# Attention scores in fixed pairs of PSUM banks, a shorter routing chain, and 64 idle products ahead of the first unit

## The edit

- The six banks of scores are addressed singly. The first block of a unit is always in banks 0 and 1, the second in banks 2 and 3. Side jobs take one bank, 4 and 5 in turn; a maximum takes both.
- To fit one bank, q and k are projected, copied and split apart; normalisation goes in four jobs of half the width instead of two, the transpose back in two instead of one. The side jobs stand at other places in the list, and batch 0 has its maxima later (units 2 to 7 instead of 0 to 3).
- q and k have semaphores of their own. The first unit waits for `k2s` and `qs` alone; batch 0's `ks` is loaded only after these have landed.
- After the opening jobs, TensorE issues 64 products of the bf16 identity with a repeated identity (128 rows, 512 columns) into the accumulator banks, which nobody reads, and then waits for the first loads.
- Some GpSimd work of the opening (`scales` of the last two groups, the factors of the residual) moves behind units 4, 7 and 9.
- Routing: tiles of an expert by integer masking instead of a comparison with 32 steps; the copies `hot` and `tot` and several small steps go; the lane of a token by masking instead of a sum over `reached`; the product with the tile number goes to GpSimd; `atlane` is made by two wide operations of 16 tiles each instead of 32 of one tile. The product of places starts when the first half is there, not after the first four tiles.

```diff
-LOADED = 16 * 4
+LOADED = 16 * 2
...
+    opening = [("feat", 0, 0, 0), ("kweight", 0, 0, 0), ("turn", 0, 0, 0), ("k2weight", 0, 0, 0), ("proj", 0, 0, 0),
+               ("proj", 0, 1, 0), ("turn", 1, 0, 0), ("proj", 0, 2, 0), ("proj", 1, 0, 0), ("proj", 1, 1, 0),
+               ("proj", 1, 2, 0), ("v", 0, 0, 0)]
+    jobs = [(*job, k % 6) for k, job in enumerate(opening)]
+    side = [4]
+
+    def extra(kind, b, n):
+        jobs.append((kind, b, n, 0, side[0]))
+        side[0] = 9 - side[0]
+
     for b in range(B):
-        before, after, ahead = b > 0, b + 1 < B, b + 2 < B
+        behind, after, ahead = b > 0, b + 1 < B, b + 2 < B
         for n in range(UNITS):
-            jobs += [("unit", b, n, 0), ("unit", b, n, 1)]
-            if b == 0 and n < 4:
-                jobs += [("max", 0, 2 * n, 0), ("max", 0, 2 * n + 1, 0)]
-            if n == (0 if before else 4):
-                jobs.append(("negmax", b, 0, 0))
-            if n == 0 and ahead:
-                jobs.append(("turn", b + 2, 0, 0))
-            if n in (1, 3) and before:
-                jobs.append(("norm", b - 1, n // 2, 0))
-            if n == 2 and ahead:
-                jobs.append(("qk", b + 2, 0, 0))
-            if n == 4 and ahead:
-                jobs.append(("k2", b + 2, 0, 0))
-            if n == 5 and before:
-                jobs.append(("back", b - 1, 0, 0))
-            if n == 6 and after:
-                jobs.append(("v", b + 1, 0, 0))
-            if n == 7 and before:
-                jobs.append(("out", b - 1, 0, 0))
+            jobs += [("unit", b, n, 0, 0), ("unit", b, n, 1, 2)]
+            late = 0 if behind else 1
+            if n == 0 and behind:
+                extra("negmax", b, 0)
+            if n == late and ahead:
+                extra("turn", b + 2, 0)
+            if n in (1, 3) and behind:
+                for half in range(2):
+                    extra("norm", b - 1, n - 1 + half)
+            if n == 2 + late and ahead:
+                extra("proj", b + 2, 0)
+                extra("proj", b + 2, 1)
+            if n == 4 + late:
+                if ahead:
+                    extra("proj", b + 2, 2)
+                if after:
+                    extra("v", b + 1, 0)
+            if n == 5 and behind:
+                extra("back", b - 1, 0)
+                extra("back", b - 1, 1)
+            if n == 7 and behind:
+                extra("out", b - 1, 0)
+            if b == 0 and 2 <= n < 8:
+                jobs += [("max", 0, m, 0, 4) for m in ((n - 2,) if n < 6 else (2 * n - 8, 2 * n - 7))]
+            if b == 0 and n == 8:
+                extra("negmax", 0, 0)
             if n >= 8 and after:
-                jobs.append(("max", b + 1, n - 8, 0))
-    jobs += [("norm", B - 1, 0, 0), ("norm", B - 1, 1, 0), ("back", B - 1, 0, 0), ("out", B - 1, 0, 0)]
-    return [(*job, k % SLOTSC) for k, job in enumerate(jobs)]
+                jobs.append(("max", b + 1, n - 8, 0, 4))
+    for kind, count in (("norm", 4), ("back", 2), ("out", 1)):
+        for n in range(count):
+            extra(kind, B - 1, n)
+    return jobs
...
+    AWAKE = 64
...
-        sc = ctx.enter_context(nc.psum_tensor("scores", [P, SLOTSC, 1024], F32))
+        sc = ctx.enter_context(nc.psum_tensor("scores", [P, 6, T], F32))
...
+            def store_all(b):
                 for n in range(2):
+                    sp.wait_ge(part1_s, 3 * b + n + 1)
                     store(b, n, 0)
-                sp.wait_ge(qk_split, b + 1)
-                for n in range(2):
+                    sp.wait_ge(parts_s, 3 * b + n + 1)
...
+            store_all(0)
+            sp.wait_ge(stored[0], SPLIT)
+            load_k2(0)
+            load_q(0)
+            sp.wait_ge(k2_loaded[0], LOADED)
+            sp.wait_ge(q_loaded[0], LOADED)
             sp.wait_ge(pads_s, 1)
-            for b in range(2):
-                store_qk(b)
-                store_k2(b)
-                sp.wait_ge(stored[b], SPLIT)
-                load_k2(b)
-                load_qk(b)
-                if b == 0:
-                    sp.wait_ge(qk_loaded[0], LOADED)
+            load_k(0)
+            sp.wait_ge(k_loaded[0], LOADED)
+            store_all(1)
+            sp.wait_ge(stored[1], SPLIT)
+            load_k2(1)
+            load_q(1)
+            sp.wait_ge(pads_s, 2)
+            load_k(1)
...
-                if kind == "qk":
-                    dve.wait_ge(qk1_s, b + 1)
-                    src = ps.rearrange("p (n t) -> p n t", n=2)
-                    ch.link(V.tensor_tensor(rem[:, 0:2], src, parts[:, u, 0:2, 0, :], ALU.subtract))
-                    V.sem_inc(qkrem_s, 1)
-                    ch.link(V.tensor_copy(parts[:, u, 0:2, 1, :], rem[:, 0:2]))
-                    V.tensor_tensor(parts[:, u, 0:2, 2, :], rem[:, 0:2], parts[:, u, 0:2, 1, :], ALU.subtract)\
-                        .then_inc(qk_split, 1)
-                if kind == "k2":
-                    dve.wait_ge(k21_s, b + 1)
-                    ch.link(V.tensor_tensor(rem[:, 2], ps[:, 0:T], parts[:, u, 2, 0, :], ALU.subtract))
-                    V.sem_inc(k2rem_s, 1)
-                    ch.link(V.tensor_copy(parts[:, u, 2, 1, :], rem[:, 2]))
-                    V.tensor_tensor(parts[:, u, 2, 2, :], rem[:, 2], parts[:, u, 2, 1, :], ALU.subtract)\
-                        .then_inc(k2_split, 1)
...
+                    dve.wait_ge(part1_s, 3 * b + n + 1)
+                    ch.link(V.tensor_tensor(rem[:, n], ps, parts[:, u, n, 0, :], ALU.subtract))
+                    V.sem_inc(rest_s, 1)
+                    ch.link(V.tensor_copy(parts[:, u, n, 1, :], rem[:, n]))
+                    V.tensor_tensor(parts[:, u, n, 2, :], rem[:, n], parts[:, u, n, 1, :], ALU.subtract)\
+                        .then_inc(parts_s, 1)
...
-                    dve.wait_ge(njob, 2 * b + n + 1)
+                    dve.wait_ge(njob, 4 * b + n + 1)
                     s = ps.rearrange("p (h r) -> p h r", r=SUM)
-                    ch.link(V.tensor_scalar(den[:], s[:, :, HD], EPS_LIN if n == 0 else 0.0, None, ALU.add))
-                    ch.link(V.reciprocal(rden[:], den[:]))
-                    V.tensor_tensor(ytok[:, n].rearrange("p t (h d) -> p (t h) d", d=HD), s[:, :, 0:HD],
-                                    rden[:].unsqueeze(2).broadcast_to([P, TPB * H, HD]), ALU.mult).then_inc(normed, 1)
+                    g, half_t = n % 2, TPB // 2
+                    ch.link(V.tensor_scalar(den[:, g], s[:, :, HD], EPS_LIN if n < 2 else 0.0, None, ALU.add))
+                    ch.link(V.reciprocal(rden[:, g], den[:, g]))
+                    V.tensor_tensor(ytok[:, n // 2, half_t * g:half_t * g + half_t].rearrange("p t (h d) -> p (t h) d", d=HD),
+                                    s[:, :, 0:HD], rden[:, g].unsqueeze(2).broadcast_to([P, half_t * H, HD]),
+                                    ALU.mult).then_inc(normed, 1)
...
-            free = [None] * SLOTSC
-
-            def take(slot, reader, value):
-                if free[slot]:
-                    pe.wait_ge(*free[slot])
+            free = [None] * 6
+
+            def take(bank, banks, reader, value):
+                for used in {free[k] for k in range(bank, bank + banks)} - {None}:
+                    pe.wait_ge(*used)
                     pe.sem_inc(pe_go, 1)
-                free[slot] = (reader, value)
+                free[bank:bank + banks] = [(reader, value)] * banks
...
+                    if (b, n, a) == (0, 0, 0):
+                        pe.wait_ge(const_s, 1)
+                        for k in range(AWAKE):
+                            nc.tensor.matmul(acc[:, k % 2, :], identb[:], identb[:].unsqueeze(1).broadcast_to([P, TPB, P]),
+                                             start=True, stop=True)
                     if a == 0 and n == 0:
-                        pe.wait_ge(qk_loaded[u], LOADED * (b // 2 + 1))
+                        pe.wait_ge(q_loaded[u], LOADED * (b // 2 + 1))
                         pe.sem_inc(pe_go, 1)
-                        pe.wait_ge(k2_loaded[u], LOADED // 2 * (b // 2 + 1))
+                        pe.wait_ge(k2_loaded[u], LOADED * (b // 2 + 1))
...
+            pool.wait_ge(tile_s, 1)
+            nc.gpsimd.tensor_tensor(intile[:, :, 0, :], intile[:, :, 2, :], tileno[:].unsqueeze(2).broadcast_to([P, NT, SLOTS]),
+                                    ALU.mult).then_inc(lane_s, 1)
...
-            pe.wait_ge(tile_s, 2)
-            pe.wait_ge(lane_s, 1)
+            pe.wait_ge(lane_s, 2)
             for t in range(NT):
-                if t % TPB == 0:
-                    pe.wait_ge(tile_s, 3 + t // TPB)
+                if t % HALVES == 0:
+                    pe.wait_ge(tile_s, 2 + t // HALVES)
...
-            ch.link(V.tensor_reduce(total[:], cand[:], AX.X, ALU.max))
-            ch.link(V.tensor_tensor(hot[:].rearrange("p e t -> p t e"), cand[:], total[:].unsqueeze(2).broadcast_to(wide),
-                                    ALU.is_equal))
```

(132 more changed lines are left out.)

116 lines of the change are left out of this document (47 added, 69 removed).

## The program it belongs to

```python
x = x + attn_a(layernorm(x))   # 16 heads of 8: rmsnorm, q, k, v; causal linear attention with
                               # quadratic features, softmax attention in a window of 64, @ Wout
x = x + ffn(layernorm(x))      # 8 experts, top 1 (same weights in both calls)
x = x + attn_b(layernorm(x))   # RWKV form, 3 projections, decaying sums over time
x = x + ffn(layernorm(x))

def ffn(x):
    route = softmax(x @ router_w + router_b)
    max_prob, max_ind = max(route), argmax(route)
    for e in range(8):
        a, g = split(x @ w1[e])
        out = where(max_ind == e, (silu(a) * g) @ w2[e], out)
    return out * max_prob
```

## The kernel as it stood

| what | value |
|---|---|
| profiled execution | 906.6 us, span 904.9 us, mean granted clock 0.885 |
| PE, DVE, ACT, POOL busy | 78%, 54%, 45%, 44% |
| attention | about 0 to 424 us |
| first ffn: norm and routing, experts | about 424 to 476, 476 to 604 us |
| second ffn: norm and routing | about 715 to 767 us |

### One profiled run, no edit

How to read it: one execution, slowest core, us unless ns; L and a number is a source line. 1 busy time by engine, 2 the same in 40 slices (tenths; PEclk the granted TensorE clock), 3 DMA queues, 4 the chain that set the end, 5 groups by cost and what they waited for, 6 DMA issues and landing times. The chain is left out here.

```text
span 904.9 us, 23409 instructions
## 1 busy us (share of the span) xinstructions
PE 705.3 (78%) x9043; PEld 495.8 (55%) x9043; DVE 492.2 (54%) x1104; ACT 407.9 (45%) x577; POOL 394.9 (44%) x646
## 2 busy tenths in 40 slices
PE   3178898988888889994827999960898472999994
PEld 2033445454545455544817999950444371899994
DVE  6964635454545442514594555533599658455552
ACT  1047666767676667781203333311665111333331
POOL 4665151514242424342205666621596410566662
PEclk9669999999999998998557999995899655899998
DMA  4876443534353432001972222204000315222220
GB/s 118 192 179 166 90 128 73 143 76 128 73 144 74 125 92 43 8 2 40 266 162 60 65 66 68 65 25 105 0 1 0 65 30 95 71 62 63 66 64 2
DMA packets 67499, 74.50 MB, mean 82 GB/s; under 512 B 11643, under 2 KB 60413, under 8 KB 65088
## 3 DMA queue, kind: packets, MB, share of 16 engines
q1 hardware_dynamic: 59856, 57.81, 26.7%
q0 software_dynamic: 6240, 14.93, 6.0%
q10 hardware_dynamic: 1296, 0.27, 0.2%
HBM read 40.63 MB, written 32.80 MB: 81 GB/s over the span
## 5 line engine op out<-in xcount | busy, mean ns | idle before, releaser
L447 ACT ACTIVATE prob<-scores 128x768 f32<-128x768 f32 (+1 forms) x192 | 164.8, 883 | 74.8 <-PE scores L588 73.7
L395 POOL TENSOR_SCALAR_AFFINE_SELECT prob<-prob 128x256 f32<-128x256 f32 x256 | 104.4, 424 | 213.4 <-ACT prob L447 211.6
L1122 PE MATMUL ffn_up<-ffn_xTs,ffn_w1c 128*128 128x128 f32 x1248 | 156.2, 279 | 0.9 <-DVE ffn_xTs L1093 0.9
L1122 PEld LDWEIGHTS ffn_up<-ffn_xTs,ffn_w1c 128*128 128x128 f32 x1248 | 149.4, 196 | 1.5 <-issue 1.5
L637 PE MATMUL acc<-prob,vpad 128*32 128x64 f32 (+4 forms) x3072 | 128.5, 297 | 11.4 <-issue 10.2
L1033 POOL DMA_INDIRECT ffn_xt<-ffn_xn_dram,tokens x78 | 76.4, 980 | 97.2 <-SPq L999 74.1
L1068 ACT ACTIVATE ffn_sa<-ffn_up 128x512 f32<-128x512 f32 x78 | 46.6, 597 | 156.8 <-PE ffn_up L1122 156.8
L558 DVE TENSOR_REDUCE mx<-scores 128x8 f32<-128x1024 f32 x64 | 77.9, 1223 | 64.1 <-PE scores L618 63.4
L1133 PE MATMUL ffn_y_ps<-w2s,ffn_hgT 128*128 x624 | 90.0, 287 | 4.1 <-DVE ffn_hgT L1104 2.0
L588 PE MATMUL scores<-qs,k2s 48*128 48x256 bf16 (+3 forms) x512 | 69.4, 311 | 30.3 <-DMA ks<-parts_dram 22.8
L1133 PEld LDWEIGHTS ffn_y_ps<-w2s,ffn_hgT 128*128 128x128 f32 x624 | 75.5, 191 | 22.0 <-issue 21.8
(11 more groups left out here) (221 smaller groups left out, 1106.0 us busy)
## 6 DMA issues: line engine op xcount, KB each, us to landing
parts_dram<-parts SPq DMA_DIRECT2D x144, 128.0 KB, 1.9
k2s<-parts_dram SPq DMA_DIRECT2D x16, 384.0 KB, 4.6
qs<-parts_dram SPq DMA_DIRECT2D x16, 384.0 KB, 4.5
ks<-parts_dram SPq DMA_DIRECT2D x16, 384.0 KB, 4.6
ffn_xn_dram<-xn SPq DMA_DIRECT2D x8, 516.0 KB, 9.3
ffn_xn_dram<-X SPq DMA_DIRECT2D x8, 512.0 KB, 9.8
w1s<-in_L_ffn_w_dram SPq DMA_DIRECT2D x8, 512.0 KB, 6.8
w2s<-in_L_ffn_w_dram SPq DMA_DIRECT2D x8, 256.0 KB, 7.2
```

Source lines behind the costliest of these rows:

```text
L395: sel = nc.gpsimd.affine_select(out=m, in_=m, compare_op=ALU.is_ge, fill=0.0, base=0, pattern=[[0, 2], [1, P]], channel_multiplier=-1)
L447: nc.scalar.activation(prob[:, n % RP, a, :].rearrange("p (h n) -> p h n", h=2)[:, :, 0:w], ps.rearrange("p (h n) -> p h n", h=2)[:, :, 0: ...
L1122: mm = nc.tensor.matmul(up[:, s % 2, a, P * k:P * k + P], w1c[:, s % 2, a, P * k:P * k + P], xT[:, s % R, :], start=True, stop=True)
```

## On the chip

Change in run time: -1.2%.

The changed kernel takes 897.85 us (median of four runs, 894.27 to 899.20) against 907.19 us before on the same chip: a ratio of 0.9884, 95% interval 0.9853 to 0.9915. It is faster by 9.3 us, where 25 us were forecast. The profiled executions have spans of 904.9 and 895.1 us.

What follows compares the result with a forecast made beforehand. Bounds: loads in the opening, TensorE (88% busy) in steady attention, VectorE's chain in the routings. Savings of 8, 7 plus 1 for the drain, and 10 us sum to 26: 908.5 becomes 882; forecast 883 us, range 870 to 900.

Steps and rivals of the forecast that it cites:

- the opening (8 us): Before and into the first units: fewer loads start units 5 us earlier, a full clock gives 3 to 4; 8 us saved.
- the routing (10 us): Both routings: product and lane sum leave VectorE's chain, small operations become wide ones; 5 us each, 10 in all.
- the rest of the attention (8 us): Steady attention: fewer TensorE waits on readers of shared slots, 7 us, plus 1 us from the pipelined drain.
- an earlier start: Opening: six loads cut to four ahead of the first unit, two thirds of their 17 us, start 5 us earlier.
- the clock that the 64 idle products would keep full: Opening: idle products fill the gap; if the clock stays full, the first ten microseconds of units give 3 to 4 us.
- the 27 given: Opening: the 64 idle products last at most 27 us at half clock, from four 512-column scores in 1.03 us.
- the fear that two slots for units would make TensorE wait on ScalarE: Attention: waits at each of 128 units, 0.3 us each, with idle products ending late, give about 925 us; slower 0.06.
- the drain, put at 1 us less: End of the attention: the pipelined drain saves 1 us.
- put at 4.7 us: Routing: two wide operations replace 32 for `atlane` (6.36 us), about 4.7 us at 1.17 ns per element.

## Review

### Why the forecast had the direction and not the size

Forecast was 26 us less; the medians differ by 9.3 us and the profiled spans by 9.8. The shortfall of 16 us lies in two of the three terms of the sum, the opening (8 us) and the routing (10 us); the rest of the attention (8 us) came out. The clock's cost, below, is TensorE's busy time times the part of the full clock that was not granted, added up over the profile; a time at equal clock is the time less that cost.

**The main cause.** The new attention is 12.9 us shorter at equal clock (413.5 to 400.6 us), but in that execution it ran at a lower granted clock, which took 9.7 us back: the clock's cost rose from 10.5 to 20.2 us, by 8.8 us in batch 0 (5.8 to 14.6) and 2.4 in the drain, and fell by 1.5 in between. Two further executions of this very attention had costs of 13.2 and 4.4 us with 401.2 us at equal clock both times. So the gain of the schedule at equal clock is firm, and what the clock leaves of it is not: the three costs have a mean of 12.6 us, against 10.5 and 9.3 us in two profiles of the attention before, and 20.2 is the highest of all. That this execution lost so much is in part bad luck. The medians too differ by more than the edits explain, 897.9 us on one chip, 892.4 on another, and 885.5 us on a third for the kernel that differs only by 1.2 us of routing. Whether the clock does that as well is not shown: one execution of the changed kernel took 898.9 us at a mean granted clock of 0.897, another 896.8 us at 0.880.

**Opening: forecast 8 us less, came out 5.6 us more up to the end of batch 0.** This is the step that failed: the forecast took 5 us of an earlier start as won and added 3 for the clock that the 64 idle products would keep full. The start came 9.5 us earlier. The loads it waits for took 12.5 us in place of 17, as foreseen (two thirds), and were also issued 4.9 us earlier, which was not. But `ks` landed only 2.9 us earlier than before, and the first units now run into waits in their own time, where before one wait ahead of the first unit covered all loads. TensorE's waits in batch 0, after:

```profile
PE scores L602 <- DMA qs<-parts_dram: 3.2, 1, 3.2
PE scores L616 <- issue: 2.9, 1, 2.9
PE scores L624 <- DVE mx L573: 2.8, 2, 1.4
PE scores L624 <- DVEq L535: 2.5, 1, 2.5
PE scores L624 <- DVE nm L556: 2.0, 1, 2.0
PE scores L624 <- DMA ks<-parts_dram: 1.5, 1, 1.5
```

All but the first (which lies ahead of the stretch) and the stall in issue are waits of maxima, for `ks` or for VectorE to empty the pair of banks. Idle time in batch 0 doubles from 7.3 to 14.6 us, and at equal clock only 3.2 us of the earlier start are left at the end of batch 0. In place of the 3 us that the clock was to give, it cost 8.8 us more. The products ended 3.2 us before the loads, the clock was at half within 3 us of the first unit's start in every profile of the new attention, and without the 64 products the kernel took 895.4 us, against 897.9 and 892.4 with them. Their length, 13.98 us, was forecast well (14), but not by its row: four scores in 1.03 us at half clock would make 64 last 16.5 us, not the 27 given. That the doubled idle time is why the clock falls is likely but not shown: waits of 2.5 and 2.6 us at the same place were followed by half clock in one execution and by full clock in another. The Trainium skill, TensorE: Matmul & The Clock Gate (Part 1, what's actually happening), says that the gate's timing runs free of the kernel and so differs from run to run; the three executions of one attention, with 4.4 to 20.2 us, agree. The same passage of the Trainium skill puts the penalty of the ramp to the full clock under 1% of a typical span; that is one ramp, and here, where the clock fell several times, the attention's cost went up to 2.3% of the span (20.2 of 895.1).

**Rest of the attention: forecast 8 us less, came out 8.9.** The sum of this term held, in part by chance. Waits on the slots of side jobs fell by 6.6 us, and the fear that two slots for units would make TensorE wait on ScalarE was unfounded: such waits come to about 3 us from 60 to 420 us. What I had not foreseen is its shape, 13.6 us won in batches 1 to 5 and 4.0 lost in 6 and 7, where few side jobs are left; the drain, put at 1 us less, took 0.7 more. With all jobs turned through three pairs of banks, as before the change, batches 1 to 7 took 299.5 us at equal clock, against 297.1 with fixed banks and 305.2 before, so most of the gain is that of the finer side jobs and their new places.

**Routing: forecast 10 us less, came out 6.6.** The mechanism was right and one size was off. The two wide operations for `atlane` were put at 4.7 us and took 6.56, because the product moved to GpSimd (4.25 us) ran beside the first and stretched it from 2.28 to 4.37 us. With the product back on VectorE they took 4.49 us and the chain, from the first addition to the last token number, 20.6 in place of 21.2 us, although VectorE did the 1.46 us of the product as well; before the change it took 24.7. The new routing alone, put into the kernel before, gave 5.4 us (interval 2.1 to 8.3).

The Trainium skill, SBUF — State Buffer (two separate sides), says that VectorE with two SBUF inputs and GpSimd share a pair of ports which one holds for its whole instruction while the other is blocked. That the two hinder each other agrees with 2.28 against 4.37 us; but VectorE's operation started 0.17 us before GpSimd's and both ended within 0.1 us, so these spans show no order in which the first finished undisturbed. GpSimd's recorded spans are rough, and its product was not timed alone.

### What to carry to other kernels

Judge a change of schedule by the time at equal clock as well as by the clock itself: where TensorE goes stop and go, executions of one program can differ by as much as the change is worth (here 879.2 to 891.7 us in four). An earlier start is worth only what the next wait leaves of it, so read the waits of the stretch that it moves into. Work moved from VectorE to GpSimd is not free while VectorE has a wide operation running; here the chain was 0.6 us shorter with it left there.

### What was not expected of the hardware

- One attention program, profiled three times, lost 20.2, 13.2 and 4.4 us of TensorE time to the low clock. Its batch 0 took 71.9, 70.9 and 61.4 us.
- 64 products of 512 columns ran at the full clock for 14 us, but 3.2 us of idle time later the first scores ran at half clock (1.04 us for four). On another chip the same program's first scores came after 3.8 us of idle time and still ran at the full clock, then too at half within 3 us:

```profile
39.28 0.69 PE L602 MATMUL scores<-qs,k2s 48*128 48x512 bf16 x4 [3.83 <-DMA qs<-parts_dram]
40.88 0.50 PE L602 MATMUL scores<-qs,k2s 48*128 48x384 bf16 x2 [0.90 <-ACT prob L469]
```

- A GpSimd product of 128x1248 bf16 took 4.25 us where VectorE took 1.46, and stretched the VectorE operation beside it from 2.28 to 4.37 us.
